# One fused leaky step in a resampling convolution, and routing step rows one batch behind

**Trace summary.** How to read it: one execution, slowest core, us unless ns; L and a number is a source line. 1 busy time by engine, 2 the same in 40 slices (tenths; PEclk the granted TensorE clock), 3 DMA queues, 4 the chain that set the end, 5 groups by cost and what they waited for, 6 DMA issues and landing times. The chain is left out here.

```text
span 6919.2 us, 180965 instructions
## 1 busy us (share of the span) xinstructions
PE 5461.1 (79%) x64000; PEld 3846.6 (56%) x64001; DVE 4341.0 (63%) x8947; ACT 3715.6 (54%) x6112; POOL 4134.2 (60%) x3009
## 2 busy tenths in 40 slices
PE   3787777787777778777654555499999999999984
PEld 2666666666666666666544444355555555555544
DVE  6777777777777777766556666455555444555531
ACT  2666666666666666666566666444444444444431
POOL 3777777777777777777311011156666666666641
PEclk9999999999999999999866666699999999999996
DMA  6322333223332332212322222378888888888868
GB/s 133 87 84 81 87 87 87 79 85 87 87 88 77 88 87 81 65 60 66 106 94 84 95 89 83 96 165 174 174 174 174 174 174 174 174 174 174 174 131 313
DMA packets 851877, 824.28 MB, mean 119 GB/s; under 512 B 570418, under 2 KB 637106, under 8 KB 851764
## 3 DMA queue, kind: packets, MB, share of 16 engines
q1 hardware_dynamic: 727840, 507.73, 24.7%
q0 software_dynamic: 122304, 314.64, 22.3%
q10 hardware_dynamic: 1620, 0.64, 0.0%
HBM read 382.47 MB, written 440.40 MB: 119 GB/s over the span
## 5 line engine op out<-in xcount | busy, mean ns | idle before, releaser
L247 POOL TENSOR_TENSOR z<-z_leaky,z 128x1242 f16<-128x1242 f32 x512 | 1263.8, 2468 | 663.5 <-ACT z L323 628.7
L323 ACT ACTIVATE z<-z_leaky 128x1242 f16<-128x1242 f32 x512 | 634.3, 1239 | 1142.5 <-DVE z_leaky L425 1142.5
L409 DVE SCALAR_TENSOR_TENSOR z_leaky<-z_ps,z_relu 128x828 f32<-128x828 f32 (+1 forms) x1024 | 775.8, 799 | 736.0 <-ACT z_relu L300 736.0
L1320 POOL DMA_INDIRECT tokens<-e_y,e_scatter_ids x512 | 797.7, 1558 | 627.6 <-ACT e_y L1366 510.5
L442 PE MATMUL z_ps<-c_up_cols_hi,v_hi 128*128 128x138 f16 (+1 forms) x5120 | 947.6, 230 | 0.0
L442 PE MATMUL z_ps<-c_up_cols_lo,v_hi 128*128 128x138 f16 (+1 forms) x5120 | 934.7, 224 | 0.0
L442 PE MATMUL z_ps<-c_up_cols_hi,v_lo 128*128 128x138 f16 (+1 forms) x5120 | 934.3, 224 | 0.0
L442 PE MATMUL w_ps<-c_down_main_hi,z 128*128 128x64 f16 x8192 | 446.9, 194 | 584.3 <-issue 430.8
L442 PEld LDWEIGHTS w_ps<-c_down_main_hi,z 128*128 128x128 f16 x8192 | 396.9, 98 | 726.1 <-issue 725.9
L1433 PE MATMUL e_h_ps<-e_xt_hi,e_w_hi 128*128 128x512 f16 x2048 | 776.9, 379 | 1.0 <-DVE e_xt_lo L1386 1.0
L1433 PE MATMUL e_h_ps<-e_xt_lo,e_w_hi 128*128 128x512 f16 x2048 | 777.0, 379 | 0.0
(11 more groups left out here) (229 smaller groups left out, 16130.3 us busy)
## 6 DMA issues: line engine op xcount, KB each, us to landing
e_w_f<-w_dram SPq DMA_DIRECT2D x192, 512.0 KB, 5.6
normed_rows<-zeros SPq DMA_DIRECT2D x132, 576.0 KB, 4.8
tokens<-zeros SPq DMA_DIRECT2D x132, 512.0 KB, 4.8
x_ring<-x_dram SPq DMA_DIRECT2D x128, 512.0 KB, 4.1
out_dram<-out_sb SPq DMA_DIRECT2D x512, 128.0 KB, 2.0
normed_rows<-r_rows SPq DMA_DIRECT2D x28, 1152.0 KB, 4.4
r_xs<-out_dram SPq DMA_DIRECT2D x31, 1024.0 KB, 5.2
tokens<-r_xt SPq DMA_DIRECT2D x28, 1024.0 KB, 6.5
```

Of the source, the lines that this page charges most:

```text
L247: pool.tensor_tensor(ZD[1][:, s].rearrange("p a b -> p (a b)"), zk[:, s], ZD[0][:, s].rearrange("p a b -> p (a b)"), ALU.subtract).then_in ...
L323: act.activation(ZD[0][:, o].rearrange("p a b -> p (a b)"), zk[:, o], ACT.Copy).then_inc(s_zh, 1)
L409: dve.scalar_tensor_tensor(out=zk[:, o, a * 3 * UP:b * 3 * UP].rearrange("p (a b) -> p a b", b=3 * UP), in0=z_ps[:, a:b, 0:3 * UP], scalar ...
L1320: pool.indirect_dma_start(xtok, bass.IndirectOffsetOnAxis(ap=scatter_ids[:, s, t:t + 1], axis=0), yb[:, s, t], None, compute_op=ALU.add).t ...
```

**Old kernel.**

| of the kernel before | |
|---|---|
| time, three runs | 6902.67, 6913.89, 6919.34 us |
| the profiled execution: time, span | 6920.81 us, 6919.2 us |
| busy share of the span: PE, DVE, ACT, POOL | 79%, 63%, 54%, 60% |
| 2000 to 2400 us (convolution), busy of 400 us: PE, DVE, ACT, POOL | 316.90, 313.18, 255.16, 314.83 us |
| two starts of GpSimd's z subtraction, one iteration apart | 1998.00, 2004.26 us |
| one w cast of ScalarE, one x cast of ScalarE (every second iteration) | 0.65, 0.62 us |
| two starts of ScalarE's scores, one routing batch apart | 3600.27, 3637.37 us |
| one cast of the normed rows, one copy of the tokens (ScalarE, routing) | 1.91, 1.86 us |
| VectorE in one batch: from the biased scores to the end of the group penalty | 3601.36 to 3612.80 us |
| VectorE in one batch: from the statistics to the variance | 3620.79 to 3626.01 us |

**Computes.**

```python
def conv(x, bias, up_filter, down_filter):          # x: [8, 512, 64, 64] float32
    y = upfirdn2d_sep(x, up_filter, 2, 1, (11, 10, 11, 10), 4.0)   # 64x64 -> 138x138
    y = y + bias[None, :, None, None]
    y = jnp.where(y >= 0, y, y * 0.2) * sqrt(2)
    y = jnp.clip(y, -256, 256)
    return upfirdn2d_sep(y, down_filter, 1, 2, (0, 0, 0, 0), 1.0)  # -> 64x64

def gate(x2, gate_w, gate_b):                       # 64 experts, 8 groups, 4 kept, 8 chosen
    scores = sigmoid(x2 @ gate_w.T)
    s = (scores + gate_b).reshape(T, 8, 8)
    top_groups = top_k(top_k(s, 2)[0].sum(-1), 4)[1]
    ...
    idx = top_k(s, 8)[1]
    w = take_along_axis(scores, idx, axis=1)
    return w / w.sum(-1, keepdims=True) * 2.5, idx

x = x + conv(ln_channels(x), ...)
t = to_tokens(x)                                    # 32768 tokens of 512
t = t + moe(ln_tokens(t), ...)                      # silu(x w1) * (x w3), then w2, 1024 rows per expert
return from_tokens(t, x)
```

**Patch.** In the convolution the relu and the leaky step each become one instruction over all three banks, at lag 6 instead of 7, and stand last in the iteration of ScalarE and VectorE; the matmuls over columns wait once for the whole leaky step of the group before. On VectorE the clip (lag 7) comes first, then v, output, w and the statistics. On ScalarE the order becomes v, z, w, x, rest columns, relu. In the routing, the step rows of batch b - 1 run in iteration b, three tiles ahead of the deviation and one behind it; the normalization goes from ScalarE to GpSimd as subtract and multiply; the last batch's step rows run behind the loop.

```diff
 # convolution, GpSimd
-                g, on = gated(k, 8)
-                s = u % 2
+                g, on = gated(k, 7)
+                s, o = u % 2, 1 - u % 2
 # convolution, ScalarE
-                g, on = gated(k, 7)
-                if on:
-                    for n, (a, b) in enumerate(PARTS_Z):          # ((0, 2), (2, 3))
-                        act.wait_ge(s_zmm, 2 * g + n + 1)
-                        wait(act, s_zk, 2 * (g - 1) + n + 1)
-                        act.activation(zr[:, a:b], z_ps[:, a:b, 0:3 * UP], ACT.Relu, scale=0.2).then_inc(s_zr, 1)
                 g, on = gated(k, 5)                               # v cast
...
+                g, on = gated(k, 7)                               # z cast
+                if on:
+                    act.wait_ge(s_clip, g + 1)
+                    wait(act, s_wmm, g - 1)
+                    wait(act, s_zc, g - 1)
+                    act.activation(ZD[0][:, o].rearrange("p a b -> p (a b)"), zk[:, o], ACT.Copy).then_inc(s_zh, 1)
+                g, on = gated(k, 9)                               # w cast
...
                 if s == 0:                                        # x cast
...
                 g, on = gated(k, 8)                               # rest columns
...
+                g, on = gated(k, 6)
+                if on:
+                    act.wait_ge(s_zmm, g + 1)
+                    wait(act, s_zk, g)
+                    act.activation(zr[:], z_ps[:, :, 0:3 * UP], ACT.Relu, scale=0.2).then_inc(s_zr, 1)
 # convolution, VectorE: clip, v, output, w, statistics, leaky step
                 g, on = gated(k, 7)
                 if on:
-                    wait(dve, s_zl, g - 1)
-                    for n, (a, b) in enumerate(PARTS_Z):
-                        dve.wait_ge(s_zr, 2 * g + n + 1)
-                        dve.scalar_tensor_tensor(out=zk[:, o, a * 3 * UP:b * 3 * UP].rearrange("p (a b) -> p a b", b=3 * UP),
-                                                 in0=z_ps[:, a:b, 0:3 * UP], scalar=-CLAMP, in1=zr[:, a:b], op0=ALU.max,
-                                                 op1=ALU.min).then_inc(s_zk, 1)
+                    dve.wait_ge(s_zk, g + 1)
+                    dve.tensor_scalar(zk[:, o], zk[:, o], CLAMP, None, ALU.min).then_inc(s_clip, 1)
...
+                g, on = gated(k, 6)
+                if on:
+                    wait(dve, s_zl, g - 1)
+                    dve.wait_ge(s_zr, g + 1)
+                    dve.scalar_tensor_tensor(out=zk[:, s].rearrange("p (a b) -> p a b", a=3), in0=z_ps[:, :, 0:3 * UP],
+                                             scalar=-CLAMP, in1=zr[:], op0=ALU.max, op1=ALU.min).then_inc(s_zk, 1)
 # convolution, TensorE, columns up
                 pe.wait_ge(s_vl, g + 1)
+                wait(pe, s_zk, g)
                 for c in range(3):
-                    if c != 1:
-                        wait(pe, s_zk, 2 * (g - 1) + c // 2 + 1)
...
-                    if c:
-                        m.then_inc(s_zmm, 1)
+                m.then_inc(s_zmm, 1)
 # routing, VectorE
                 d.begin(PRO + b * DSTEPS)
+                past(0, 6)
...
-                past(0, 5)
+                past(6, 9)
 # routing, GpSimd
+            def normed(b, s):
+                pool.wait_ge(s_dd, step(b, "rstd"))
+                pool.sem_inc(s_pass, 1)
+                wait(pool, s_xl, b)
...
+                for i in range(TB):
+                    m = pool.tensor_scalar(xn[:, i], xt[:, s, i], mv[:, i, 0:1], rstd[:, i:i + 1], ALU.subtract, ALU.mult)
+                m.then_inc(s_xn, 1)
...
             def iteration(b, blk, q, s):
-                x_lo(b + 1, 1 - s)
+                x_lo(b, s)
+                normed(b + 1, 1 - s)
 # routing, ScalarE
+            def past_tile(b, s, i):
+                if i == 0:
+                    act.wait_ge(s_dd, step(b, "edge"))
+                wait(act, s_oh, (b - 1) * TB + i + 1)
+                for k in range(TOPK):
+                    m = edge_row(act, s, i, k)
+                m.then_inc(s_ba, 1)
...
             def iteration(b, blk, q, s):
+                first = isinstance(b, int) and b == 0
+                for i in range(TB - 1):
+                    if not first:
+                        past_tile(b - 1, 1 - s, i)
                 deviation(b + 1)
+                if not first:
+                    past_tile(b - 1, 1 - s, TB - 1)
+                copied(b + 2, s)
+                x_hi(b, s)
                 scored(b + 1)
-                act.wait_ge(s_dd, step(b, "edge"))
-                for i in range(TB):
-                    wait(act, s_oh, (b - 1) * TB + i + 1)
-                    for k in range(TOPK):
-                        m = act.activation(past_lo[:, i, k, 0:EDGES], edges16[:, 0:EDGES], ACT.Sign,
-                                           bias=edge[:, s, i, k:k + 1])
-                    m.then_inc(s_ba, 1)
-                normed(b + 1, 1 - s)
-                copied(b + 2, s)
 # behind the routing loop
+        @block2.scalar
+        def _(act):
+            for i in range(TB):
+                for k in range(TOPK):
+                    m = edge_row(act, last % 2, i, k)
+            m.then_inc(s_fa, 1)
```

More of the change, by code:

```diff
@@ L47, in conv_phase @@
     CH = 4
-    PARTS_Z = ((0, 2), (2, 3))
     NCH = G // SPAN
@@ L246, in lead @@
                     wait(pool, s_wmm, g - 1)
-                    pool.tensor_tensor(ZD[1][:, s].rearrange("p a b -> p (a b)"), zk[:, s],
-                                       ZD[0][:, s].rearrange("p a b -> p (a b)"), ALU.subtract).then_inc(s_zl, 1)
+                    pool.tensor_tensor(ZD[1][:, o].rearrange("p a b -> p (a b)"), zk[:, o],
+                                       ZD[0][:, o].rearrange("p a b -> p (a b)"), ALU.subtract).then_inc(s_zl, 1)
                     pool.wait_ge(s_zl, g + 1)
-                    pool.tensor_tensor(ZC16[:, s], Z16[:, s, :, CG:CG + 1, MAIN:UP].broadcast_to([P, 2, CG, REM]),
+                    pool.tensor_tensor(ZC16[:, o], Z16[:, o, :, CG:CG + 1, MAIN:UP].broadcast_to([P, 2, CG, REM]),
                                        corner_mask.rearrange("p (a c r) -> p a c r", a=1, r=REM)
@@ L303, in lead @@
                     act.wait_ge(s_vmm, g + 1)
-                    wait(act, s_zmm, 2 * (g - 1))
+                    wait(act, s_zmm, g - 1)
                     act.activation(VD[0][:, o].rearrange("p i a -> p a i"), v_ps[:, :, 0:2 * VW],
                                    ACT.Copy).then_inc(s_vh, 1)
+                g, on = gated(k, 7)
[6 more added lines that the diff above has]
+                if on:
+                    act.wait_ge(s_wmm, g + 1)
+                    wait(act, s_omm, g - 1)
+                    act.activation(WR[0][:, o], wr_ps[:, 0:(CG + 1) * H], ACT.Copy).then_inc(s_wh, 1)
                 if s == 0:
@@ L312, in lead @@
                         act.activation(XD[0][:, 1 - u // 2], xn[:, 1 - u // 2], ACT.Copy).then_inc(s_xh, 1)
[L313 to L323, removed]
                 g, on = gated(k, 8)
@@ L400, in lead @@
                 s, o = u % 2, 1 - u % 2
-                g, on = gated(k, 0)
-                if on and stats_too:
-                    part(state["n"] + 1, g % G, u)
                 g, on = gated(k, 7)
                 if on:
-                    wait(dve, s_zl, g - 1)
-                    for n, (a, b) in enumerate(PARTS_Z):
-                        dve.wait_ge(s_zr, 2 * g + n + 1)
-                        dve.scalar_tensor_tensor(out=zk[:, o, a * 3 * UP:b * 3 * UP].rearrange("p (a b) -> p a b", b=3 * UP),
-                                                 in0=z_ps[:, a:b, 0:3 * UP], scalar=-CLAMP, in1=zr[:, a:b], op0=ALU.max,
-                                                 op1=ALU.min).then_inc(s_zk, 1)
+                    dve.wait_ge(s_zk, g + 1)
+                    dve.tensor_scalar(zk[:, o], zk[:, o], CLAMP, None, ALU.min).then_inc(s_clip, 1)
                 g, on = gated(k, 5)
@@ L417, in lead @@
                                       ALU.subtract).then_inc(s_vl, 1)
[L418 to L425, removed]
                 g, on = gated(k, 10)
@@ L431, in lead @@
                                       ring[:, slot(g), :], ALU.add).then_inc(s_ob, 1)
+                g, on = gated(k, 9)
+                if on:
+                    dve.wait_ge(s_wh, g + 1)
+                    dve.tensor_tensor(WR[1][:, o], wr_ps[:, 0:(CG + 1) * H], WR[0][:, o], ALU.subtract).then_inc(s_wl, 1)
+                g, on = gated(k, 0)
+                if on and stats_too:
+                    part(state["n"] + 1, g % G, u)
+                g, on = gated(k, 6)
+                if on:
+                    wait(dve, s_zl, g - 1)
+                    dve.wait_ge(s_zr, g + 1)
+                    dve.scalar_tensor_tensor(out=zk[:, s].rearrange("p (a b) -> p a b", a=3), in0=z_ps[:, :, 0:3 * UP],
+                                             scalar=-CLAMP, in1=zr[:], op0=ALU.max, op1=ALU.min).then_inc(s_zk, 1)
             state = {"n": -1}
@@ L677, in route_phase @@
```

(83 more changed lines are left out.)

**Outcome.** Slower: a run takes 0.88% more time than it did.

The kernel after the change takes 6973.14 us (median of four runs, 6970.45 to 6980.39) against 6914.4 us before: a ratio of 1.0088, 95% interval 1.0076 to 1.0100. It is slower by 59 us, where 354 us less were forecast. The profiled execution after took 6980.39 us; its span is 6978.7 us.

What follows compares the result with a forecast made beforehand. An in-order chain, no engine being full, was taken to bound the convolution; routing waited on step rows and counts. From 6914 us, less 92 (convolution) and 274 (routing), plus 12 (last batch): 6560 us, range 6470 to 6660.

Steps and rivals of the forecast that it cites:

- The loop through the banks: Convolution: column matmuls 2.4, relu 1.2 and leaky step 1.5 us form a new loop of 5.2 us, not setting the period.
- the forecast chain: Convolution: in-order loop over ScalarE and VectorE sets the period, about 6.2 us before the change and 6.0 after.
- The rival that was named: Convolution: unsplit relu on single-buffered banks makes the steps run one after another, 6.9 us a group, about 7000 us; chance 0.03.
- the full routing gain of 262: Routing: 274 us saved over 28 batches, less 12 us for the last batch's step rows standing alone.
- The clip at 1.14 us: Convolution, VectorE: the clip takes 1.14 us of the period and follows the leaky step directly after the change.
- The term for the unsplit relu: Convolution, ScalarE: relu in one instruction adds about 0.35 us to the period, beside 0.87 for two thirds of it.
- the forecast gain: Convolution: 0.18 us saved in each of 512 groups, 92 us in all.
- Routing at 27.3 us a batch: Routing: period falls from 37.1 to about 27.3 us, step rows overlapping VectorE's group selection; listing and counts take 2.7.

**Why the prediction was wrong.**

The main cause of the loss: **relu and leaky step as one instruction each over all three banks put TensorE onto the path, and its clock then fell.** With the same new order but both steps in two parts (two banks, then one), the program takes 6816 us instead of 6973, and the convolution 157.8 us less. Of these, 91.8 us go with the clock: with TensorE's pauses filled by unused matmuls, the fused kernel's convolution falls from 3387.6 to 3295.8 us and the granted clock rises from 0.95 to 0.99. The other 66 us are not pulled apart by a run. By the traces about 44 of them lie in the last image, which has no statistics on VectorE: there the kernel in two parts takes 308 us for its last 56 groups, the filled fused one 352. In these groups the leaky step starts 0.88 us after the relu instead of 1.30, and the clip then starts ahead of GpSimd's step and takes 0.84 us on average instead of 1.32.

Step by step:

- **The loop through the banks: 5.2 us, staying below the chain.** This is the step that failed on the outcome. The forecast summed this loop (column matmuls, relu, leaky step) with column matmuls of 2.4 us, their time at 2.4 GHz (2.4, 1.2 and 1.5 add to 5.1, not 5.2). After the change they wait for the whole leaky step, and the relu waits for all of them. In every second iteration TensorE paused for about 0.8 and 1.0 us, and in 95 groups of 512 the column matmuls then took more than 3.2 us, 4.04 in the median, which is the 1.2 GHz level for most of their time (granted clock 0.57 in one such stretch). The relu waited 1.3 us for them (median) and the iteration took about 7.5 us, in 93 iterations. At that level the loop is 4.04 + 1.20 + 1.45 = 6.7 us and no longer below the forecast chain's 6.0; at full clock it does stay below, the relu's wait in the filled kernel being 21.6 us in all. The Trainium skill, "TensorE: Matmul & The Clock Gate", section "Part 1: The HAM clock gate (the "warmup" mystery)", says that a clock gate on the array passes half or all of the pulses, depending on how busy the array has recently been. The trace agrees as to the two levels. The total busy time does not explain the fall: over 3000 us TensorE was busy 2388 us before, at 0.99, and 2400 after, at 0.95; the filled kernel, with 420 us more, shows only that without the pauses the clock stays at 0.99.
- **The rival that was named** (column matmuls, relu, leaky step and subtractions one after another in every group, 6.9 us a group, about 7000 us, 3 chances in 100) is close to what happened in the 93 long iterations, but there for slow matmuls, which it did not foresee, and not in every group. That its 7000 us lies near 6973 is luck: it adds about 350 us of convolution to the full routing gain of 262, where 139.5 and 78.6 were measured. The matmuls' head start over the leaky step, which the change took away, had hidden slow matmuls before: 8 groups had columns of more than 3.8 us there too, and the relu waited for none of them.
- **The clip at 1.14 us and the new chain at 6.0.** At full clock, too, the iterations stayed at 6.3 us (mean of the two medians), as before. The clip was mis-sized. The 1.14 us is that of a clip (VectorE's minimum with the clamp) that starts 0.82 us into a GpSimd step of 1.27 us; such clips took 1.12 us (medians). Right behind the leaky step, every second clip starts 0.31 us into the same step and takes 1.63 us: it ends 0.66 us after that step in both places. The clip's mean was 1.22 us before and 1.30 in the filled kernel; alone it takes 0.81. The term for the unsplit relu was a little short as well: 1.30 us from its start to that of the leaky step, where 0.87 + 0.35 were summed. With the two GpSimd steps cut to 4 of 64 columns the iterations without an x cast took 5.67 us instead of 6.43 and those with one stayed at 6.18. The forecast chain gives 5.73 and 6.27 for these; but the clip took only 0.92 us there, so that the agreement is in part luck. The 0.76 us in every second iteration, about 195 us in all, is what the clip beside GpSimd costs in the new order, twice the forecast gain; part of it was there before the change. The Trainium skill, "GPSIMD Engine Reference", section "8. Key points", says that GpSimd shares its SBUF interfaces with VectorE and contends with instructions in a 2-port mode or with two SBUF inputs. The clip's times agree, though no run here shows the mode in which it runs.
- **The order of the loop alone** was worth little: with both steps in two parts, the convolution took 3229.8 us against 3248.1 before. Of these 18 us, 41 come from the last image, and image boundaries give 14 back (12.9 against about 11 us each).
- **Routing at 27.3 us a batch.** Right in direction: with the routing part alone the program took 6838.6 us against 6911.7, a ratio of 0.9896 (0.9880 to 0.9913). But the batch came to 34.4 us. The largest single miss is again a collision: the subtraction that GpSimd makes of each batch's rows now falls beside VectorE's comparison, which took 2.85 us instead of 0.42. With the subtraction cut to 32 of 512 values it took 0.42 us again and the routing 74 us less. The comparison has two SBUF inputs, one of the two cases that the Trainium skill names in the same section. The rest is read from the trace, not tested: listing and counts behind the last step rows took 4.3 us instead of the forecast 2.7, VectorE's stream starts 5.4 to 5.8 us late at the later blocks of four, and the batch that takes over a finished list is about 3.2 us longer than its neighbours. Before the change the later batches differed by at most 1.7 us, so these pieces seem to have been hidden then.

**What to carry to other kernels.**

Sum a new loop at the slower clock as well: where a change makes TensorE wait for whole steps of other engines, price its matmuls at the lower level too, and see whether the loop then still stays below. Cutting a step over single-buffered banks into two parts costs a little (relu 1.26 instead of 1.20 us, leaky step 1.52 instead of 1.45) and gives TensorE its start back; here it was worth 158 us. When an instruction of VectorE moves, look at what GpSimd does at the new moment: the same clip cost 0.81 us alone, 1.12 us where it started late in a GpSimd step and 1.63 us where it started early in the same step. A duration read from the old place is not that of the new one.

**What the runs showed of the hardware that was not expected.**

More work made the kernel faster: 30 unused matmuls in every two iterations took 86 us off the total. VectorE and GpSimd did not merely slow each other down here, they took turns. The clip, where it started inside one of three GpSimd steps, ended 0.66 to 0.67 us after the end of that step: all 492 times in the filled kernel, and the same before the change, whether it then took 0.94 or 1.63 us. The comparison of 128x256 values, which takes 0.42 us alone, ended 0.28 us after the GpSimd subtraction in all 27 cases after the change; one subtraction ran from 4058.84 to 4062.90 us and the comparison from 4060.33 to 4063.18. Where the clip started first, it kept its 0.81 us and the GpSimd step took longer, as in the last image of the kernel in two parts, where the product takes 1.85 to 1.92 us instead of 1.27:

```profile
3083.18 0.82 DVE L404 TENSOR_SCALAR z_leaky<-z_leaky 128x1242 f32<-128x1242 f32 x1
```

```profile
3083.29 1.85 POOL L268 TENSOR_TENSOR xn<-x_less_mean,stats 128x512 f32<-128x512 f32 x1
```
